# One transformer block on one core: loads reordered, the second norm and the routing logits moved into attention, prefix sums by scans

**Profile.** One profiled execution on the slowest core, in us unless ns is written; L12 is line 12 of the kernel. 1 busy time (PEld: TensorE's weight loads), 2 busy tenths in 40 slices (PEclk: granted clock), 3 DMA queues, 4 the chain that ended last, 5 costly groups with the idle time before them and its releaser, 6 DMA issues.

```text
span 1098.9 us, 20825 instructions
## 1 busy us (share of the span) xinstructions
PE 901.1 (82%) x6980; PEld 755.4 (69%) x6981; DVE 758.7 (69%) x1621; ACT 560.6 (51%) x1054; POOL 687.0 (63%) x647
## 2 busy tenths in 40 slices
PE   4583799999999999999999996535991499999930
PEld 4472477888888888887887875524980399999920
DVE  5664788788887878888787884667660266666656
ACT  1201487777777777777777783112440144444410
POOL 4412487878878788787878786203888455555544
PEclk9686899999999999999999998556996599999975
DMA  5644261323523134232333100740222333333355
GB/s 174 243 183 100 42 174 34 92 47 64 163 45 92 35 76 147 62 83 45 73 103 89 38 19 1 293 105 33 92 90 89 96 114 118 116 116 120 100 190 193
DMA packets 65104, 112.31 MB, mean 102 GB/s; under 512 B 16847, under 2 KB 41814, under 8 KB 63150
## 3 DMA queue, kind: packets, MB, share of 16 engines
q1 hardware_dynamic: 46950, 76.94, 25.9%
q0 software_dynamic: 6912, 17.84, 4.6%
q10 hardware_dynamic: 11168, 16.52, 4.4%
HBM read 45.86 MB, written 41.16 MB: 79 GB/s over the span
## 4 chain that ended last, share of the span: by engine, by line
PE 67%; DVE 12%; POOL 11%; issue 4%; DMA 3%; ACT 2%; SPq 0%; POOLq 0%; DVEq 0%; ACTq 0%
PE bank L621 12%; PE bank L622 12%; PE bank L623 12%; PE bank L738 9%; PE bank L761 8%; PE bank L974 6%; POOL slots L1789 5%; POOL w_lo L1793 2%; PE bank L946 2%; PE bank L855 2%; POOL p_lo L1736 1%; PE bank L715 1%; PE bank L832 1%; DVE h L1464 1%; DMA rows_f<-turns 1%
## 5 line engine op out<-in xcount | busy, mean ns | idle before, releaser
L1736 POOL TENSOR_TENSOR p_lo<-p_f,p_hi 128x512 f16<-128x512 f32 x256 | 312.3, 1226 | 85.9 <-ACT p_f L1521 83.1
L1518 ACT ACTIVATE p_hi<-bank,log_up 128x512 f16<-128x512 f32 x256 | 176.1, 688 | 134.9 <-PE bank L623 134.4
L1165 DVE TENSOR_REDUCE nmax<-bank 128x1 fp32r<-128x512 f32 x256 | 173.9, 686 | 68.5 <-PE bank L738 65.8
L1521 ACT ACTIVATE p_f<-bank,log_up 128x512 f32<-128x512 f32 x256 | 175.0, 684 | 0.9 <-POOL p_lo L1736 0.9
L738 PE MATMUL bank<-qk 128*128 128x512 f32 x256 | 152.5, 599 | 6.1 <-DVE nmax L1165 3.8
L761 PEld LDWEIGHTS bank<-vals,p_hi 128*128 128x128 f16 x2048 | 109.5, 97 | 59.2 <-POOL p_lo L1736 30.5
L1145 DVE TENSOR_TENSOR qk<-rows_f,qk 128x512 fp32r<-128x512 f32 (+1 forms) x128 | 143.2, 1119 | 2.0
L761 PE MATMUL bank<-vals,p_hi 128*128 128x66 f16 x2048 | 138.6, 194 | 3.2 <-POOL p_lo L1736 3.0
L761 PE MATMUL bank<-vals,p_lo 128*128 128x66 f16 x1024 | 121.0, 193 | 0.0
L1714 POOL TENSOR_TENSOR turns<-turns 128x512 f32<-128x512 f32 x64 | 90.1, 1410 | 47.1 <-DVE turns L1139 47.1
L1789 POOL DMA_INDIRECT slots<-h,slot_i x64 | 62.5, 977 | 67.9 <-DVE slot_i L1355 50.8
(11 more groups left out here) (228 smaller groups left out, 2014.7 us busy)
## 6 DMA issues: line engine op xcount, KB each, us to landing
rows_f<-turns SPq DMA_DIRECT2D x64, 256.0 KB, 3.9
slots<-pad ACTq DMA_DIRECT2D x4, 2880.0 KB, 11.2
h<-slots SPq DMA_DIRECT2D x80, 144.0 KB
w_hi<-parts SPq DMA_DIRECT2D x16, 512.0 KB, 7.5
rows_f<-kl_f SPq DMA_DIRECT2D x32, 192.0 KB, 3.0
w_raw<-in_w SPq DMA_DIRECT2D x4, 1408.0 KB, 10.6
h_dram<-h_hl SPq DMA_DIRECT2D x3, 1024.0 KB, 4.8
qk<-lat_st SPq DMA_DIRECT2D x16, 192.0 KB, 3.5
```

Source lines behind the costliest of these rows:

```text
L1165: dve.tensor_reduce(nmax[:, k % MAXES:k % MAXES + 1], max_bank[q % 2][:], AX_X, ALU.max, negate=True)\
L1518: act.activation(p_hi[:, u % TB, :], score_bank[u % 2][:], ACT.Exp, bias=log_up[:, 0:1], scale=SCALE)
L1521: act.activation(p_f[:, u % 2, :], score_bank[u % 2][:], ACT.Exp, bias=log_up[:, 0:1], scale=SCALE)\
L1736: pool.tensor_tensor(p_lo[:, u % TB, :], p_f[:, u % 2, :], p_hi[:, u % TB, :], ALU.subtract).then_inc(s_pl, 1)
```

**Old kernel.**

| | us |
|---|---|
| median of 3 runs | 1101.95 |
| the profiled execution, its own time | 1101.17 |
| its span in the trace | 1098.9 |
| busy: PE / DVE / POOL / ACT | 901.1 / 758.7 / 687.0 / 560.6 |

**Computes.**

```python
mod = (_silu(c) @ wmod).reshape(4, 6, 1, -1)
sa, ca, ga, sb, cb, gb = (mod[:, i] for i in range(6))
ga = (2 * (ga >= 0) - 1) * jnp.maximum(jnp.abs(ga), 0.25)      # gb likewise
h = _layernorm(x) * (1 + ca) + sa
x = x + ga * attn(h)          # 16 heads, rope, softmax over 512 keys, latents of 48 and 64
h = _layernorm(x) * (1 + cb) + sb
x = x + gb * ffn(h)
...
def ffn(xt):                                    # xt: 2048 x 256
    scores = sigmoid(xt @ gate_w.T)             # 16 experts in 4 groups
    sg = scores.reshape(T, 4, 4)
    _, gidx = top_k(sg.max(-1), 2)
    gmask = one_hot(gidx, 4).sum(axis=1)
    _, idx = top_k((sg * gmask[:, :, None]).reshape(T, 16), 4)
    w = take_along_axis(scores, idx); w = w / w.sum(-1, keepdims=True)
    combine = einsum('tk,tke->te', w, one_hot(idx, 16))
    g = silu(einsum('td,eid->tei', xt, W1)) * einsum('td,eid->tei', xt, W3) * combine[:, :, None]
    y = einsum('tei,edi->td', g, W2)
    return y + (silu(xt @ Ws1.T) * (xt @ Ws3.T)) @ Ws2.T
```

**Patch.**

- Prologue: the order of the loads is changed (the rest of `wmod` and all of `wrope` go ahead of the stores), the evictions of the latents go from VectorE to ScalarE, the low half of `wrope` is formed before the second half of the latents' work. The four batches' gates are evicted by ScalarE, and their sign and size steps run in units 4 to 19 of attention. Scale and shift of the second norm are formed as columns; the store and reload of them as rows is gone.
- Attention: for batches 0 to 2 the second norm's statistics, norm, transposes, logits and transposes back are put into the next batch's units. Their rows go to DRAM and come back after the loop. The weights of the experts are loaded from unit 232 on.
- After the loop only batch 3 is left to norm. The routing runs on 12 tiles first and on 4 at the end; prefix sums are single scan instructions.
- Scatter: at most two indirect DMAs are in flight, and GpSimd does nothing else; the low parts of the weights are formed by VectorE within the shared expert's steps. The expert loop is unrolled.

The diff, cut to its core:

```diff
+STATS_AT, NORM_AT, TURN_AT, LOGIT_AT, BACK_AT = (15, 16, 17, 18), (23, 24, 25, 26), (31, 36), 42, (47, 52)
...
+    for b in range(NB - 1):
+        first = (b + 1) * H * TB
+        for k in range(KD):
+            at[first + TURN_AT[k]].append(("ht", b, k))
+        at[first + LOGIT_AT].append(("lg", b))
+        for n in range(2):
+            at[first + BACK_AT[n]].append(("bt", b, n))
...
+            load_inputs(0)
+            load_inputs(1)
             sp.dma_start(wdn_s[:], wdn).then_inc(ld_d, 16)
+            sp.dma_start(wmod_s[:, :, 2 * D:], wmod[:, :, 2 * D:]).then_inc(ld_m, 16)
+            load_inputs(2)
+            load_inputs(3)
             sp.dma_start(wqup_s[:], wqup).then_inc(ld_c, 16)
             sp.dma_start(wkup_s[:], wkup).then_inc(ld_c, 16)
             sp.dma_start(qnwb_s[:], qnw_bc).then_inc(ld_c, 16)
             sp.dma_start(kvw_s[:], kvw).then_inc(ld_c, 16)
             half_w = KD * PAIRS * 2 * P // 2
             sp.dma_start(wr_raw[:, 0:half_w], wrope[:, 0:half_w]).then_inc(ld_b, 16)
...
-            store_inputs(1)
             sp.dma_start(wr_raw[:, half_w:], wrope[:, half_w:]).then_inc(ld_b, 16)
             sp.dma_start(trig_s[:], trig).then_inc(ld_b, 16)
+            store_inputs(1)
             store_inputs(2)
...
-            store_latents(1)
-            store_latents(0)
-            for b in range(2):
-                store_modulations(b)
-                store_latents(2 + b)
-            store_modulations(2)
+                    .then_inc(p_cst, 16)
+
+            sp.wait_ge(p_st, 16 * (NB - 1))
+            fill_part(0, 0)
+            fill_rest(0)
+            sp.wait_ge(p_chi, 1)
+            sp.wait_ge(p_clo, 1)
             fill_latents(0)
             fill_latents(1)
-            fill_part(0, 0)
-            fill_rest(0)
-            store_modulations(3)
-            store_inputs(0)
+            store_latents(2)
+            store_latents(3)
             fill_part(1, 0)
             fill_rest(1)
             fill_latents(2)
             fill_latents(3)
+            shift_row(0)
+            shift_row(1)
...
+            for b in range(LAST):
+                sp.dma_start(h2[:, b * TB:(b + 1) * TB, 0:D], hx_dram[b].rearrange("p (t n) -> p t n", t=TB)).then_inc(hx_ld, 16)
             sp.wait_ge(s_x, ALL_PAIRS + 2)
-
-            for b in range(NB):
-                if b >= 2:
-                    sp.wait_ge(*modulated(b - 2))
-                sp.dma_start(modb[:, b % 2].rearrange("p a n -> p (a n)"), mod_dram[b]).then_inc(mb_ld[b % 2], 16)
-                if b == 0:
-                    sp.wait_ge(padded, 16 * NB)
-                    sp.dma_start(gw_s[:], wgate).then_inc(ld_f, 16)
-                    sp.dma_start(tab[:], route).then_inc(ld_f, 16)
-                if b == 1:
-                    sp.dma_start(w_raw[:, E:], w13[:, E:]).then_inc(ld_ws, 16)
-                    sp.dma_start(w2_s[:, E:], w2[:, E:]).then_inc(ld_ws2, 16)
-            for e in range(0, E, 4):
-                sp.dma_start(w_raw[:, e:e + 4], w13[:, e:e + 4]).then_inc(ld_w, 16)
-            sp.wait_ge(f_lg, NB)
-            sp.dma_start(w2_s[:, 0:E], w2[:, 0:E]).then_inc(ld_w2, 16)
-
-
-            sp.wait_ge(sent, 16 * NT * TOPK)
+            sp.dma_start(tab[:], route[:, R_FULL:]).then_inc(ld_f, 16)
+            sp.dma_start(w2_s[:, 0:8], w2[:, 0:8]).then_inc(ld_w2, 16)
+            sp.dma_start(w2_s[:, 13:E], w2[:, 13:E]).then_inc(ld_w2, 16)
+            sp.wait_ge(indexed, 1)
+            sp.dma_start(w2_s[:, 8:13], w2[:, 8:13]).then_inc(ld_w2, 16)
...
+            def column_modulations():
+
+                pe.wait_ge(ld_m, 16)
+                for w in range(2):
+                    for c in range(KD):
+                        for k in range(KD):
+                            mm = pe.matmul(score_bank[1][:, (w * KD + c) * NB:(w * KD + c + 1) * NB],
+                                           wmod_s[:, k, (3 + w) * D + c * P:(3 + w) * D + (c + 1) * P],
+                                           csil[:, k, :], start=(k == 0), stop=(k == KD - 1))
+                mm.then_inc(mod_mm, 1)
...
+                elif t[0] == "ht":
+                    _, b, k = t
+                    pe.wait_ge(f_xn, b + 1)
+                    for q in range(TB):
+                        mm = pe.transpose(dst[:, q * P:(q + 1) * P], stage[:, q, k * P:(k + 1) * P], ident[:])
+                elif t[0] == "lg":
+                    mm = logits(dst[:, 0:TB * E], t[1])
+                elif t[0] == "bt":
+                    mm = turn_back(dst, t[2])
...
-            pe.wait_ge(wr_h, 1)
+            aux(("pr", 0, 0))
+            aux(("pr", 1, 0))
             pe.wait_ge(ab_h, 1)
             pe.wait_ge(ab_l, 1)
+            pe.wait_ge(p_clo, 1)
             pe.wait_ge(zeroed, 2)
-            for k, t in enumerate(AUX_FIRST):
-                aux(t)
-                if k < NB:
-                    row_modulations(k)
-                if k < 2:
-                    turn_latents(2 + k)
-
-            pe.wait_ge(ld_v, 48)
-            for q in range(4):
-                if q >= 2:
-                    pe.wait_ge(m_ev, q - 1)
-                for pr in range(2 * q, 2 * q + 2):
-                    for s in range(2):
-                        mm = pe.matmul(out_bank[q % 2][s * KL:(s + 1) * KL, (pr % 2) * D:(pr % 2 + 1) * D],
-                                       wvup_s[:, 2 * pr + s, :], wout_s[:, 2 * pr + s, :], start=True, stop=True)
-                mm.then_inc(m_mm, 1)
+            aux(("kl", 0))
+            aux(("pr", 0, 1))
+            pe.wait_ge(c_sil, 2)
+            row_modulations(0)
+            aux(("pr", 1, 1))
+            turn_latents(2)
+            turn_latents(3)
+            row_modulations(1)
+            aux(("kl", 1))
+            value_weights()
+            row_modulations(2)
             pe.wait_ge(p_clo, NB)
+            pe.wait_ge(spared, 2)
+            for k in range(TB):
+                score_max(k)
+            row_modulations(3)
+            for k in range(TB, 2 * TB):
+                score_max(k)
+            aux(("pr", 0, 2))
+            aux(("pr", 1, 2))
             pe.wait_ge(g_ev, NB)
-            pe.wait_ge(mb_ev, NB)
-            pe.wait_ge(spared, 3)
...
-            for t in AUX_AT[UNITS]:
-                aux(t)
-
-
-            pe.wait_ge(s_x, ALL_PAIRS + 2)
-            pe.wait_ge(ld_f, 32)
-            def turn_inputs(n):
-                pe.wait_ge(*modulated(LOGIT_ORDER[n]))
-                if n >= 2:
-                    pe.wait_ge(f_h2T, n - 1)
...
+            def last_turned(k):
+                for q in range(TB):
+                    mm = pe.transpose(bank[k][:, q * P:(q + 1) * P], h2[:, LAST * TB + q, k * P:(k + 1) * P], ident[:])
+                mm.then_inc(f_last, 1)
+
+            def count():
+
+                chosen = above.rearrange("p t e -> p e t")
+                pe.matmul(bank[6][:, 0:NT * E], tri_s, chosen, start=True, stop=True)
+                pe.matmul(bank[6][:, NT * E:], ones_s, chosen, start=True, stop=True).then_inc(counted, 1)
...
+            pe.wait_ge(s_exp, UNITS)
+            pe.wait_ge(s_max, UNITS)
+            pe.wait_ge(s_norm, HEADS)
+            pe.wait_ge(f_xn, NB)
+            for k in range(KD):
+                last_turned(k)
+            logits(bank[2][:, 0:TB * E], LAST).then_inc(f_last, 1)
+            for n in range(2):
+                turn_back(bank[3 + n], n).then_inc(f_last, 1)
+            pe.wait_ge(hx_ld, 16 * LAST)
             pe.wait_ge(w_h, 1)
             pe.wait_ge(w_l, 1)
-            for t in range(-2, -1):
-                shared_position(t, t % 2)
-
+            shared_position(-3, 1)
+            for t in AUX_LIST[-2:]:
+                pe.wait_ge(*read_out(t))
             pe.wait_ge(masked, 1)
-            pe.matmul(bank[6][:, 0:NT * E], tri_s, above[:].rearrange("p t e -> p (t e)"), start=True, stop=True)
-            pe.matmul(bank[6][:, NT * E:], ones[:], above[:].rearrange("p t e -> p (t e)"), start=True, stop=True)\
-                .then_inc(counted, 1)
+            count()
+            pe.wait_ge(f_sg, NB)
+            pe.wait_ge(f_h2, 2 * NB)
+            shared_position(-2, 0)
+            shared_position(-1, 1)
             pe.wait_ge(indexed, 1)
...
+                if GATES_AT <= u < GATES_AT + 4 * NB:
+                    safe_gate((u - GATES_AT) // 4, (u - GATES_AT) % 4)
                 if u % TB in (1, 2) and u // TB + LEAD < HEADS:
...
+                if b >= 0 and v in STATS_AT:
+                    second_statistics(b, STATS_AT.index(v))
+                if u == UNITS - 5:
+                    dve.wait_ge(w_h, 1)
+                    dve.tensor_tensor(ws_lo[:], ws_raw[:], ws_hi[:].bitcast(F32), ALU.subtract).then_inc(w_l, 1)
+
...
+            dve.wait_ge(ld_t, 32)
+            dve.wait_ge(f_sg, LAST)
+            best_groups(first)
+            gated(ALL_PAIRS // 2 - 1, 0)
+            gated(ALL_PAIRS // 2 - 1, 1)
+            best_experts(first)
+            for q in range(TB):
```

(183 more changed lines are left out.)

841 lines of the change are left out of this document (409 added, 432 removed).

**Outcome.** Run time went down by 7.0%.

The kernel takes 1024.84 us after the change (median of 4 runs, 1022.43 to 1026.20), against 1101.50 us in the runs beside it. The ratio is 0.9302, with a 95% interval from 0.9283 to 0.9321. The profiled execution took 1026.20 us, its span is 1024.4 us. Ratios and their intervals leave out executions more than 1.5% above the fastest of the same kernel; the profile of the experiment with the gates' steps is of such an execution (1056.54 us), whose excess lies in the scatter stage.

A forecast was written before the change was run, and what follows sets the result against it. Four stages were taken to bound the kernel one after another: prologue, attention, norm with logits and routing, and scatter. 1102 - 20 + 11 - 30 - 27 = 1036 us, 8 times in 10 between 1012 and 1062 us.

The forecast's parts named there:

- Prologue: Before attention: earlier weight requests and copies, gates and modulation stores out of VectorE's order start attention about 20 us sooner.
- Attention: In attention, TensorE is already full, so the transposes and logits of three batches add 11 us.
- Norm, logits and routing: Between attention and the slots: a quarter of norm and logits stays, routing ends on 64 columns; 33 us left, 30 saved.
- Scatter: From 748 to 865 us: sixteen low-weight formations leave GpSimd, two in flight hardly slow the issues; 27 us saved.
- The second half of that step: In the scatter stage: TensorE's shared expert then ends shortly before the scatter; no separate size.
- The strongest way to a slower kernel: Scatter landings twice as long, 2.5 us an issue (80 us more), attention 30 us more: about 1145 us; slower overall 0.06.
- The unrolled expert loop: In the experts' stage: unrolling changes nothing, since TensorE is the limit there.

The follow-up runs named there:

- the experiment with the gates' steps: The kernel after the change, but VectorE does the four batches' gate steps in the prologue again; median 1045.82 us, ratio 0.9347.

**Why the prediction came true, and where its steps missed.**

The forecast was 1036 us; 1024.84 us were measured. The main cause of the gain is that work left three stretches in which TensorE is often idle: 37.1 us of the prologue, 35.3 us between attention and the scatter, and 14.7 us of the scatter; attention gave 13.4 us back, and the experts' stage hardly changed (0.8 us less). These are differences of marks in the two traces, and they add up to the 74.5 us between the spans. That the total came within 11 us of the forecast is in part luck: the prologue gained 17.1 us more than its term and the scatter 12.3 us less.

- Prologue, put at 20 us less as the least certain term: it was 37.1 us. The term was mis-sized. The reason that was named, earlier weights and copies, gates and stores out of VectorE's order, covered part of it. What the forecast had not priced is that GpSimd no longer waits for the latents' parking before it rotates the first pair, a wait of 22.9 us before the change: with that order put back alone, attention started 11.8 us later. Some 8.5 us are the gates' sign and size steps, which left the prologue: with them alone put back, attention started that much later. The rest was not tried alone, the order of the loads among it.
- Attention, put at 11 us more for the transposes and logits on a full TensorE: 13.4 us more were measured, so the size was near, but partly by luck. The added products take 12.8 us of TensorE by their lines (5.6 + 3.6 + 3.6), and yet with the gates' steps alone moved back to the prologue attention took 543.0 us, as long as the 543.7 us before the change, with all the added products in it. Something paid for them that the forecast did not have. No run tried it alone; the one candidate in the lines is that a unit's score products now stand ahead of its product for the maxima, by which the two lines concerned take 25.8 us less. What then lengthened attention were the gates' steps. On VectorE they took 13.4 us in early units; from 120 to 140 us VectorE was busy for 19.11 of 20 us and TensorE, at a mean granted clock of 0.83, for 15.64. They saved 8.5 us at the start and cost 14.1 us later; with the steps in the prologue attention ended 5.6 us sooner, and 2.2 to 4.0 us sooner than in four other kernels with the same prologue and attention. The total shows no such gain: the kernel with the steps in the prologue took 1025.31 us at best.
- Norm, logits and routing, put at 30 us less: 35.3 us. This step held in size, but not in every reason. Up to the end of the last logits 47.2 us became 25.3 us, and from there to the first issue 29.1 us became 15.7 us. Work on 64 columns instead of 256 at the end, one of the reasons named, is worth little: with all 16 tiles routed at the end the stretch grew by only 3.0 us, since the early tiles hold VectorE when the last rows of attention want it. The rest goes with the norm and logits within attention, the scans and the weights split earlier, which were not tried one by one.
- Scatter, put at 27 us less since the limit of two hardly slows the issues: 14.7 us. This step failed. With two in flight the 64 issues span 98.6 us, 1.57 us each and not 1.24: landings often took longer than the 2.48 us of the last one before the change (7.59, 4.34 and 3.98 us in the chain of waits), and from a landing to the issue that it lets go another 0.27 to 0.45 us pass, which the forecast had at nothing. GpSimd stood 24.5 us for landings. And 9.0 us of the old stage were no formation at all but one wait of GpSimd for ScalarE's high weights, which the change ended too. The second half of that step, that the shared expert ends shortly before the scatter, came out so (VectorE's last step ended at 782.3 us, the last issue started at 788.7 us), but it ran late for another reason than a full TensorE.
- That reason decides what the limit is for. With four in flight the issues came every 1.34 us, as the forecast wanted, and the kernel took 1067.92 us: ScalarE and VectorE started up to 27 us late on TensorE's products, and the shared expert ended at 828 us. With the low weights formed on GpSimd again after every fourth issue, and up to four in flight, the shared expert ran evenly and the kernel took 1035.03 us. So the formation on GpSimd had not been a pure cost: it was also a break that the other engines needed. The limit of two breaks the stream less surely: in the kernel after the change the stage took 103.3 us, 7.3 us less than with the formations, but in two other kernels with the same stage it took 113.7 and 114.9 us, and 136.9 us in one execution of a third.
- The strongest way to a slower kernel, landings twice as slow and 2.5 us an issue, did not come with two in flight. With one in flight the issues were 2.84 us apart and the kernel took 1108.56 us in a single run.
- The unrolled expert loop changed next to nothing, as said: 231.0 us against 231.8 us.

**What to carry to other kernels.**

Work that leaves a serial stretch is worth its length only if the engine that takes it has room at that moment: read the busy time of the early windows, not that of the middle. A pause that looks like pure cost may be what lets others through; take it away alone and look at every engine before it is counted as a gain. And when two kernels differ, compare marks stage by stage, since a total can hide a gain in one stage behind a loss in another.

**What the runs showed of the hardware that was not expected.**

While GpSimd issued indirect DMAs with no other work between them, TensorE's signals to ScalarE and VectorE came late, up to 27 us with 64 issues 1.34 us apart. No such wait stands in the traces with one in flight or with a pause of 1.7 us after every fourth issue. Signals from ScalarE to VectorE stayed prompt (an activation that ended at 720.19 us was followed by its reader at 720.22 us), and so did those from VectorE to TensorE (a product at 729.04 us behind a step that ended at 728.90 us). With two in flight the delay varied between kernels that were the same in this stage: 25.6, 60.1, 75.5 and 124.7 us of such waits, where the stage took 103.3, 114.9, 113.7 and 136.9 us. What the signals wait for in the chip no run here shows, nor whether taking the trace has a part in it.

GpSimd's subtraction for the last batch's inputs took 7.61 us, against 2.36 us for the other batches: it began at 42.19 us, while VectorE formed the low half of the rope weights (from 41.53 us, 4.41 us) and went on to others with two inputs. The Trainium skill, in "SBUF — State Buffer", section "Who interferes with whom", says that a VectorE instruction with two SBUF inputs contends with a GpSimd instruction that reads SBUF, and that the lock is exclusive; by that rule GpSimd stands while VectorE works, and the trace agrees in the main, with 5.2 us more, where 3.7 us overlap with that one instruction and 1.1 us with the squares of the latents from 46.47 us. The subtraction stands in the chain of the prologue.

The gates' steps point to the other side: the same four operations took 0.42, 0.68, 0.43 and 0.69 us in the prologue before the change and 1.18, 0.88, 0.69 and 0.78 us on average within attention, where GpSimd is busy too. Two of them that started there while GpSimd stood idle, at 122.63 and 131.32 us, took 0.68 and 0.41 us, as in the prologue.
